# Replicated right operands: TensorE picks replaced by transfers through memory and ScalarE copies

### What does this kernel compute?

```python
e = jnp.stack([tbl_0[ids[:, 0]], ..., tbl_47[ids[:, 47]]], axis=1)   # (512, 48, 32)

x0 = jnp.transpose(x, (0, 2, 1))                     # x is e; (B, K, F)
xk = x0
for i, (W, b) in enumerate(((W0, b0), (W1, b1))):    # W0 (48*48, 128), W1 (48*64, 128)
    cross = jnp.einsum('bkf,bkg->bkfg', x0, xk).reshape(x.shape[0], K, F * fv)
    z = jax.nn.relu(jnp.einsum('bkc,cd->bkd', cross, W) + b)
    if i != 1:
        xk, direct = jnp.split(z, 2, axis=2)         # 64 features go on, 64 go out
    else:
        direct = z
    results.append(direct)
out = jnp.concatenate(results, axis=2).sum(axis=1)   # sum over K
...
h = jnp.concatenate([out, dense_ctx], axis=1)
h = jnp.maximum(h @ W_top1 + b_top1, 0.0)
h = jnp.maximum(h @ W_top2 + b_top2, 0.0)
y = h @ W_top3
```

### What does the change do?

The eight picks of a tile, the `pick` matrix and the halves `xs`, `ys` are removed. SyncE now writes x (with five wrapped rows) to `x_dram` and y to a new `y_dram`, and loads each right operand, replicated, into a new buffer `right_sb`; ScalarE copies it to the PSUM bank where the pick put it before. The three relu instructions of layer 0 become one. Columns of a tile are ordered (sample, k) from the transposes on, so that relus write contiguous rows.

```diff
-PE_RIGHT = {0: (13, 1), 1: (14, 1), 2: (0, 0), 3: (0, 0), 4: (1, 0), 5: (4, 0), 6: (7, 0), 7: (10, 0)}
+ACT_RIGHT = {0: (10, 1), 1: (12, 1), 2: (16, 1), 3: (0, 0), 4: (2, 0), 5: (4, 0), 6: (6, 0), 7: (8, 0)}
...
-START_RIGHT = {0: (0, 3), 1: (0, 5), 2: (0, 5), 3: (0, 5), 4: (1, 4), 5: (1, 6), 6: (1, 9), 7: (1, 11)}
+START_RIGHT = {0: (0, 2), 1: (0, 4), 2: (0, 5), 3: (0, 5), 4: (1, 4), 5: (1, 4), 6: (1, 8), 7: (1, 8)}
...
+        def put_right_x(queue, t, g):
+            queue.dma_start(right_sb[:, g, :],
+                            x_dram[t % LEFTS, RIGHT[g][1], 0:V, :].unsqueeze(1).broadcast_to([V, U, COLS])) \
+                .then_inc(landed[g], 16)
...
+        def put_right_y(queue, t, g):
+            b = RIGHT[g][1]
+            queue.dma_start(right_sb[:, g, :],
+                            y_dram[t % 2, V * b:V * (b + 1), :].unsqueeze(1).broadcast_to([V, U, COLS])) \
+                .then_inc(landed[g], 16)
...
         @block.sync
...
-            for t in range(TILES):
+            for s in range(-2, TILES):
+                if s >= 0:
+                    sp.wait_ge(y_ready, s + 1)
...
+                    sp.dma_start(y_dram[s % 2], y[0:HID, s % 2, :]).then_inc(y_saved, 16)
+                    sp.wait_ge(y_saved, 16 * (s + 1))
+                    for g in range(NGX, NG):
+                        if s:
+                            sp.wait_ge(right_in[g], s)
+                        put_right_y(sp, s, g)
+                t = s + 2
+                if t >= TILES:
+                    continue
...
-                sp.dma_start(x_dram[slot], x_full[:]).then_inc(x_saved, 16)
+                sp.dma_start(x_dram[slot, :, 0:V, :], x_full[:]).then_inc(x_saved, 16)
                 sp.wait_ge(x_saved, 16 * (t + 1))
...
+                    sp.dma_start(x_dram[slot, :, V:, :], x_dram[slot, :, U:U + SHIFTS - 1, :]).then_inc(x_wrapped, 16)
+                    for g in (0, 1, 3):
+                        sp.wait_ge(right_in[g], t)
+                        put_right_x(sp, t, g)
+                    for a in range(NA):
+                        put_left(sp, t, a)
+                for b in range(NBX):
+                    put_left_mix(sp, t, b)
+                sp.wait_ge(x_wrapped, 16 * (t + 1))
+                if t:
+                    sp.wait_ge(right_in[2], t)
+                for b in range(NBX):
+                    put_right_mix(sp, t, b)
...
         @block.tensor
...
-                    last = nc.tensor.transpose(right[0:F, ROWS_BANK, k * ns:(k + 1) * ns],
+                    last = nc.tensor.transpose(right[0:F, ROWS_BANK, k::kt],
                                                rows[here, :, m % ROW_BLOCKS * K + k0 + k], ident[here, here])
...
-            def make_right(s, g):
...
-                nc.tensor.matmul(right[:, bank, :], pick[:, PICK_OF[RIGHT[g][1]], :], src, start=True, stop=True) \
-                    .then_inc(right_in[g], 1)
...
         @block.vector
...
-            def low_x(t):
...
-            def low_y(t):
...
         @block.scalar
...
-                nc.scalar.copy(xs[0:F, t % 2, :], right[0:F, ROWS_BANK, :]).then_inc(x_hi, 1)
+
+            def take_right(s, g):
+
+                bank = BANK[g]
+                of = s if g < NGX else s - 1
+                act.wait_ge(landed[g], 16 * (of + 1) * (NBX if RIGHT[g][1] == "mix" else 1))
...
+                nc.scalar.copy(right[:, bank, :], right_sb[:, g, :]).then_inc(right_in[g], 1)
...
             def relu0(t):
...
-                nc.scalar.activation(ys[0:HID, t % 2, :], acc0[0:HID, :], ACT.Relu, bias=bias0[0:HID]) \
-                    .then_inc(y_hi, 1)
...
-                nc.scalar.activation(acc0[0:HID, :], acc0[0:HID, :], ACT.Relu, bias=bias0[0:HID]).then_inc(y_full, 1)
+                    act.wait_ge(y_saved, 16 * (t - 1))
+                nc.scalar.activation(y[:, t % 2, :], acc0[:], ACT.Relu, bias=bias0[:]).then_inc(y_ready, 1)
...
             take_x(0)
             take_x(1)
             act.wait_ge(x_saved, 16)
-            for a in (1, 3, 5):
+            put_left(act, 0, 1)
+            put_right_x(act, 0, 1)
+            for a in (3, 5):
                 put_left(act, 0, a)
-            put_mix(act, 0, 2)
+            for g in (0, 1, 3, 2):
+                take_right(0, g)
```

More of the change, by code:

```diff
@@ L70 @@
 ACT_RELU1 = 3
-DVE_LOW_X = 16
-DVE_LOW_Y = 13
 DVE_SUM0 = 6
 DVE_SUM1 = 9
-START_RIGHT = {0: (0, 3), 1: (0, 5), 2: (0, 5), 3: (0, 5), 4: (1, 4), 5: (1, 6), 6: (1, 9), 7: (1, 11)}
+START_RIGHT = {0: (0, 2), 1: (0, 4), 2: (0, 5), 3: (0, 5), 4: (1, 4), 5: (1, 4), 6: (1, 8), 7: (1, 8)}
 START_ROWS_2 = (1, 5)
 START_X_2 = (1, 6)
-START_LOW_X_2 = (1, 8)
 START_RELU0 = (1, 2)
-START_LOW_Y = (1, 4)
 def right_place(t, g):
-    at, ahead = PE_RIGHT[g]
+    at, ahead = ACT_RIGHT[g]
     return START_RIGHT[g] if t == 1 else (t - ahead, at)
@@ L96, in x_place @@
     return START_X_2 if t == 2 else (t - 2, ACT_X)
-def low_x_place(t):
-    return START_LOW_X_2 if t == 2 else (t - 2, DVE_LOW_X)
 def relu0_place(t):
     return START_RELU0 if t == 0 else (t, ACT_RELU0)
[L107 to L111, removed]
 def tile_place(t):
@@ L178 @@
 PARTS_TO_FINISH = sum(1 for m, _ in PART_LIST if PARTS[m] < 4)
+PARTIAL = min(m for m in range(NBLK) if PARTS[m] < 4) * TPB // 2
+PARTIAL_SAMPLES = P // 2
 def build(nc, ids, bases, dense, table, w0_plain, w0_split, w1_plain, w1_split, b0, b1, wt1, bt1, wt2, bt2, wt3,
-          pick_c, factors_c, out):
+          factors_c, out):
     with ExitStack() as ctx:
@@ L201, in build @@
         ident = sb("ident", [P, P], F32)
-        pick = sb("pick", [P, NPICK, P], F32R)
-        xs = sb("xs", [P, 2, COLS], F32R)
         x_full = sb("x_full", [F, COLS], F32)
         left = sb("left", [P, LEFTS * SLOTS, COLS], F32)
+        right_sb = sb("right_sb", [P, NG, COLS], F32)
         y = sb("y", [P, 2, COLS], F32)
-        ys = sb("ys", [P, 2, COLS], F32R)
         z = sb("z", [P, 2, COLS], F32)
@@ L214, in build @@
         w_lo = sb("w_lo", [P, N0S + N1S, C], F32R)
-        sums0 = sb("sums0", [P, TILES // 2, P], F32)
-        sums1 = sb("sums1", [P, TILES // 2, P], F32)
+        sums0 = sb("sums0", [P, TILES // 2 - PARTIAL, PARTIAL_SAMPLES], F32)
+        sums1 = sb("sums1", [P, TILES // 2 - PARTIAL, PARTIAL_SAMPLES], F32)
         bias0 = sb("bias0", [P, 1], F32)
@@ L231, in build @@
         y_out = z[0:1, 0, :]
-        pick_f = sums1[:, 0:NPICK, :]
         flat = prod[:].rearrange("p r e c -> p (r e c)")
@@ L252, in build @@
         left_two = sem("left_two")
-        left_in = sem("left_in")
+        left_four = sem("left_four")
+        left_mix = sem("left_mix")
+        x_wrapped = sem("x_wrapped")
+        landed = [sem(f"landed{g}") for g in range(NG)]
         w0_in = sem("w0_in")
@@ L256, in build @@
         factors_in = sem("factors_in")
-        pick_in = sem("pick_in")
         small_in = sem("small_in")
@@ L260, in build @@
         consts = sem("consts")
-        picks = sem("picks")
         padded = sem("padded")
@@ L271, in build @@
         transposed = sem("transposed")
-        x_hi = sem("x_hi")
-        x_lo = sem("x_lo")
         right_in = [sem(f"right_in{g}") for g in range(NG)]
@@ L279, in build @@
         contracted = sem("contracted")
[L280 to L283, removed]
+        y_ready = sem("y_ready")
+        y_saved = sem("y_saved")
         z_ready = sem("z_ready")
@@ L292, in build @@
         block = ctx.enter_context(nc.Block())
-        x_dram = nc.dram_tensor("x_dram", (LEFTS, F, COLS), F32, kind="Internal").ap()
-        LEFT_DMAS = NA - 2 + NBX
+        x_dram = nc.dram_tensor("x_dram", (LEFTS, NBX, V + SHIFTS - 1, COLS), F32, kind="Internal").ap()
+        y_dram = nc.dram_tensor("y_dram", (2, HID, COLS), F32, kind="Internal").ap()
         def put_rows(queue, n, which):
@@ L305, in put_left, with put_left_mix, put_right_mix @@
         def put_left(queue, t, a):
[L306 to L315, removed]
+            b, half = divmod(a, V // U)
+            queue.dma_start(left[:, t % LEFTS * SLOTS + 1 + a, :],
+                            x_dram[t % LEFTS, b, U * half:U * (half + 1), :].unsqueeze(0).broadcast_to([V, U, COLS])) \
+                .then_inc(left_two if a < 2 else left_four, 16)
+        def put_left_mix(queue, t, b):
+            n = U * SHIFTS
+            queue.dma_start(left[n * b:n * (b + 1), t % LEFTS * SLOTS + MIX, :],
+                            x_dram[t % LEFTS, b, U:V, :].unsqueeze(1).broadcast_to([U, SHIFTS, COLS])) \
+                .then_inc(left_mix, 16)
+        def put_right_x(queue, t, g):
+            queue.dma_start(right_sb[:, g, :],
+                            x_dram[t % LEFTS, RIGHT[g][1], 0:V, :].unsqueeze(1).broadcast_to([V, U, COLS])) \
+                .then_inc(landed[g], 16)
+        def put_right_mix(queue, t, b):
+            n, src = U * SHIFTS, x_dram[t % LEFTS, b, U:V, :]
+            queue.dma_start(right_sb[n * b:n * (b + 1), RIGHT.index(("x", "mix")), :],
```

(134 more changed lines are left out.)

### Where does the old version spend its time?

The page is one execution under the profiler, slowest core; times in us unless marked ns, Lnnn a source line. Parts: engine busy times, 40 slices in busy tenths (PEclk is TensorE's granted clock), DMA queues, the critical chain, the costliest instruction groups (busy, mean ns, idle before and its releaser), DMA issues.

```text
span 969.6 us, 10631 instructions
## 1 busy us (share of the span) xinstructions
PE 919.7 (95%) x3624; PEld 633.0 (65%) x3624; DVE 872.8 (90%) x788; ACT 543.9 (56%) x586; POOL 800.6 (83%) x455
## 2 busy tenths in 40 slices
PE   0469999999999999999999999999999999999988
PEld 0346667766766766776766766666667766667654
DVE  4349999999999999999999999999999999999980
ACT  1236655655655656565666665656666656565642
POOL 7668999999999999999889998898899866766741
PEclk9989999999999999999999999999999999999999
DMA  4616213343321333333123433333233423213000
GB/s 151 152 35 162 66 40 83 84 92 84 91 63 47 72 83 92 84 85 90 47 54 80 99 84 84 82 71 63 59 78 84 98 80 79 65 43 86 1 0 7
DMA packets 68518, 72.73 MB, mean 75 GB/s; under 512 B 34209, under 2 KB 37537, under 8 KB 68210
## 3 DMA queue, kind: packets, MB, share of 16 engines
q1 hardware_dynamic: 61042, 67.94, 28.0%
q0 software_dynamic: 6144, 3.16, 2.1%
q10 hardware_dynamic: 1280, 0.97, 0.4%
HBM read 65.74 MB, written 3.15 MB: 71 GB/s over the span
## 4 chain that ended last, share of the span: by engine, by line
PE 91%; DMA 2%; DVE 2%; POOL 2%; issue 1%; SPq 1%; ACT 1%; POOLq 0%; ACTq 0%; DVEq 0%
PE acc L478 27%; PE acc L489 18%; PE acc L500 18%; PE acc L490 17%; PE right L458 6%; PE right L433 3%; POOL grouped L382 1%; DVE prod L662 1%; DMA x_dram<-x_full 1%; PE right L542 1%; SPq L307 1%; DMA left<-x_dram 1%; PE pprod L550 0%; PE acc L550 0%; DVE prod_lo L667 0%
## 5 line engine op out<-in xcount | busy, mean ns | idle before, releaser
L390 POOL TENSOR_TENSOR prod_lo<-prod,prod_hi 128x1024 fp32r<-128x1024 f32 x256 | 612.4, 2400 | 111.9 <-ACT prod_hi L722 107.7
L662 DVE TENSOR_TENSOR prod<-right,left 128x1024 f32<-128x1024 f32 x416 | 490.9, 1218 | 35.2 <-PE right L458 20.4
L722 ACT CAST prod_hi<-prod 128x1024 fp32r<-128x1024 f32 x256 | 266.9, 1055 | 163.3 <-DVE prod L662 163.0
L489 PE MATMUL acc<-prod_hi,w_hi 128*128 128x512 f32 x768 | 303.5, 395 | 13.4 <-issue 7.3
L478 PE MATMUL acc<-prod,w_full 128*128 128x512 f32 x640 | 303.3, 596 | 3.4 <-DVE prod L662 2.3
L500 PE MATMUL acc<-prod_lo,w_hi 128*128 128x512 f32 x768 | 302.0, 474 | 0.0
L490 PE MATMUL acc<-prod_hi,w_lo 128*128 128x512 f32 x768 | 301.5, 393 | 0.0
L382 POOL DMA_INDIRECT grouped<-in_tables,idx x192 | 187.1, 974 | 35.5 <-issue 26.0
L500 PEld LDWEIGHTS acc<-prod_lo,w_hi 128*128 128x128 f32 x768 | 144.9, 189 | 93.9 <-issue 75.1
L478 PEld LDWEIGHTS acc<-prod,w_full 128*128 128x128 f32 x640 | 121.2, 190 | 95.0 <-issue 78.1
L489 PEld LDWEIGHTS acc<-prod_hi,w_hi 128*128 128x128 f32 x768 | 144.8, 189 | 50.4 <-issue 12.7
(11 more groups left out here) (48 smaller groups left out, 259.8 us busy)
## 6 DMA issues: line engine op xcount, KB each, us to landing
left<-x_dram SPq DMA_DIRECT2D x189, 256.0 KB, 3.6
left<-x_dram SPq DMA_DIRECT2D x95, 80.0 KB
grouped<-in_tables,idx POOLq DMA_INDIRECT x192, 2.4
x_dram<-x_full SPq DMA_DIRECT2D x32, 96.0 KB, 1.9
prod<-in_w_split SPq DMA_DIRECT2D x2, 1024.0 KB, 5.5
rows<-grouped SPq DMA_DIRECT2D x8, 192.0 KB, 4.2
rows<-grouped SPq DMA_DIRECT2D x30, 48.0 KB, 3.4
left<-x_dram ACTq DMA_DIRECT2D x3, 256.0 KB, 4.4
```

Source lines behind the costliest of these rows:

```text
L390: nc.gpsimd.tensor_tensor(prod_lo[:, n % SPLIT_RING], prod[:, RING_NO[s, j] % RING], prod_hi[:, n % SPLIT_RING].bitcast(F32), ALU.subtract) \
L489: nc.tensor.matmul(acc, w_hi[:, 2 * w + e, :], hi, start=(j in (0, NP0) and e == 0), stop=False)
L662: nc.vector.tensor_tensor(prod[:, n % RING], r, two, ALU.mult).then_inc(multiplied, 1)
L722: nc.scalar.copy(prod_hi[:, n % SPLIT_RING], src).then_inc(hi_ready, 1)
```

### How long did it take before?

| what | value |
|---|---|
| time, median of 3 | 971.33 us |
| the profiled execution: time, span | 971.45 us, 969.6 us |
| busy over the span: PE, DVE, POOL, ACT | 919.7, 872.8, 800.6, 543.9 us (95, 90, 83, 56%) |
| busy in the stretch 600 to 700 us: PE, DVE, POOL, ACT | 100.00, 97.11, 90.40, 61.35 us |
| granted TensorE clock in that stretch | 1.00 |
| share of the chain that ended last: PE | 91%, of it 6% the picks (L458) |
| picks (L458) | 256 matmuls, 128 x 512 |
| low halves of x and y by VectorE (L592, L598) | 32 + 32, 684 ns each |
| relu of layer 0 by ScalarE (L728, L733, L737) | 32 of each, 684, 1219 and 649 ns |
| copy of x from PSUM by ScalarE (L713) | 32, 582 ns each |

### What did the forecast say?

The prediction took TensorE to bound the kernel: 971 us less 59 for the picks, plus 11 for GpSimd, 8 for small waits with VectorE nearly full and 3 for the start, gives 934 us, between 919 and 948.

### Did it help?

New time over old: 1.0159, so slower.

The change makes the kernel 1.6% slower: 987.03 us (median of 4, 985.32 to 989.99) against 971.64 us (median of 4), a ratio of 1.0159 with a 95% interval of 1.0129 to 1.0190. That is clear of noise, but under 2%. The prediction was 934 us, between 919 and 948. The profiled execution took 989.99 us with a span of 988.2 us.

What follows compares the result with a forecast made beforehand.

Steps and rivals of the forecast that it cites:

- In the steady state they are hidden: Doubled transfers: trips of about 1.9 us to store and 3.6 us to load fit in y's ten steps, some 15 us.
- The strongest way to end slower: SyncE's ordered queue, alternating y and x, falls behind; each tile waits some 2.3 us more than picks cost; about 985 us; slower 0.05.
- the sum: Forecast total in us: 971 - 59 + 11 + 8 + 3 = 934.
- The picks: TensorE's stream: 256 picks of 0.23 us each, 59 us, all on the chain and removed by the change.
- GpSimd: Steps with seven gathers cannot fall under about 27.22 us; over some 13 such steps about 11 us is kept back.
- VectorE: At 25.98 us a tile, 99% of TensorE's new period, small waits no longer absorbed: 0.25 us a tile, 8 us.
- the 70% expected: ScalarE's load: gains eight copies of about 0.6 us a tile, loses about as much in relus and halves.
- The start: Transfers not hidden there: first split waits behind ScalarE's four copies, the last of a transfer issued late; 3 us allowed.

### Why was the prediction wrong?

**The main cause of the outcome.** The rows of embeddings are transferred by SyncE, one queue worked off in order. The change put in front of them a wait for y, y's store and four loads; the rows then arrive late for their transposes (which bring a tile's embeddings to the features' partitions) that stand in TensorE's own fixed order, TensorE idles (44 us in eleven later tiles), and behind ten of these eleven waits it ran at half clock for some microseconds. With only the rows' transfers moved ahead of the wait for y, all new transfers and copies kept, the kernel took 942.0 us instead of 987.0, 3.1% faster than before the change instead of 1.6% slower. With only these transfers held back, the old kernel took 1000.5 us instead of 971.6 (one run). The order costs 45 us, and 36 us where about a quarter of the traffic is left out. The Trainium skill, page "DMA: Bandwidth & Descriptors", section "Anatomy of one DMA — SWDGE (gpsimd) path", says that a transfer's wait for a semaphore happens on the issuing sequencer before dispatch. The trace agrees for SyncE: the rows of one tile, gathered by then, were issued 5.7 us after y was ready, behind y's store and loads.

**"In the steady state they are hidden": the step that failed.** The prediction held that the doubled transfers cost nothing after the start, because y has ten product steps for its own trip, and for y that was right: from 120 to 940 us ScalarE never waited for y's loads. It did not ask what else stands on the same queue behind the new wait, and what time that has. The rows have four product steps between y's relu and their transposes. In tile 20 of the kernel after, TensorE came to the transposes 8.7 us after y was ready, and the rows needed 13.2 us: 5.7 us until they were issued and 7.5 us more. The y store, put at 1.9 us, took 2.8 us in the median. The strongest way to end slower named the right place, SyncE's ordered queue falling behind, but for y and x and not for the rows, and gave it one chance in twenty. That its 985 us lies near the measured 987 us is luck: it has every tile wait, and the waits stood at eleven of them. Its sum does not fit its words either: 2.3 us more than the picks cost, in 32 tiles, would be about 1045 us, and some 985 us belongs to 2.3 us of waiting in all. In the trace before, TensorE waited for rows only at the start.

**The price of a wait.** TensorE's idle time is not all: behind most waits its matmuls started 0.43 us apart instead of 0.23 for a while, at half clock. One late transfer of 4.6 us idle time made two tiles take 7.8 us more than their neighbours. No term of the sum had this.

**The picks: right.** 0.23 us of TensorE for each of 256 picks, 59 us: undisturbed tiles fell from 27.76 to 25.92 us, 1.84 us for eight picks.

**GpSimd: right.** It was expected to hold steps with seven gathers at 27.2 us and to keep back 11 us. With the rows moved, tiles 8 to 16 took 27.1 us each where TensorE wanted 26.33, and GpSimd worked through a whole step without a wait for another engine: 8 us with tile 7's 26.88 us, and 2 us at two later tiles.

**VectorE: too much.** The 8 us for waits between engines that are both nearly full did not show: with the rows moved, VectorE was 97.7% busy from 800 to 900 us, and the tiles that GpSimd did not hold took 25.92 to 26.04 us, TensorE's own time: under 1 us in all. The working also mixed two stretches: its 97.11% is of 27.76 us tiles and was multiplied by 28.16 us; the share of the new period, 99%, comes out the same. ScalarE was 65% busy in that stretch, near the 70% expected.

**The start: too little.** 3 us were allowed, for four copies of ScalarE. The third tile's transposes came 13.3 us later than before. ScalarE's first cast stands behind copies whose operands land one after another (waits of 2.7, 3.7, 4.4 and 1.6 us), and the second tile's x is stored at 48.0 instead of 34.8 us, since SyncE now waits for all of the first tile's loads before that store. With the rows moved, storing it ahead of those waits brought about 4 us; loading x's right operands for the first tile only brought 13.6 us. Traffic and order at the start are both in it, and were not separated further.

Without the late rows the sum comes near, in part because errors cancel. With the rows moved the kernel took 942 us, 8 us over the predicted time: GpSimd's 10 us were there, VectorE's 8 us were not, the third tile came 12 us later than before the change instead of 3, and tiles 4 and 5, behind the one late row that was left, took 8 us for which the sum had no term.

### What carries over to other kernels?

A new wait on a queue that works in order delays everything behind it, and the things behind it have slack of their own: list every transfer that the queue issues after the new wait, and compare, for each one, when it is now issued and landed with when its reader needs it. Issue what is ready long before ahead of what must wait; one moved block was worth 45 us here. And a stall of TensorE can cost more than its idle time, since the matmuls behind it may run at half clock: 7.8 us for 4.6 us of waiting here.

### What did the runs show of the hardware?

The granted clock fell to its lower level after rather short idle times of TensorE, but the length of a wait alone did not decide it. In the kernel after, matmuls started 0.43 us apart behind waits of 2.84 us (tile 14) and 3.44 us (tile 24), and 0.23 us apart behind a wait of 3.03 us (tile 28). In the old kernel with its rows held back, the tiles behind waits of 1.5 to 1.7 us took their usual 28.16 us; behind a wait of 2.12 us the granted clock was near half (0.52 from 809.56 to 812.56 us), behind one of 2.96 us it stayed at 1.00.

Gathers of embeddings landed later in the kernels that moved more: the median was 2.4 us before and 3.9 us after, with the mean rate over the span at 75 and 146 GB/s, and 3.2 us at 116 GB/s with the right operands of x loaded for the first tile only.
